# Giving one of two PSUM evictions of every step to VectorE in a graph network kernel

## The chip, the core and the metric

The kernel runs on one core of one Trainium2 chip. The metric is the device time of one execution in microseconds (us), lower is better. The engines are PE (TensorE), DVE (VectorE), ACT (ScalarE), POOL (GpSimd) and SP (SyncE, which only issues transfers here). Each runs its own instruction list in order and meets the others through semaphores.

## What is computed

A graph of 6250 nodes and 206250 edges with 128 features a node. Two blocks, each `x = layernorm(x + block(x))`. The first block is two mean-aggregating layers. The second, which matters here, is three relational convolutions:

```python
def rgcn_conv(x, src, dst, etype, W, root, bias):
    seg = dst * R + etype                       # R = 5 relations
    agg = segment_sum(x[src], seg, n * R)       # mean over a node's edges of each relation
    agg = where(cnt > 0, agg / maximum(cnt, 1), 0)
    return einsum('nrd,rdk->nk', agg.reshape(n, R, -1), W) + x @ root + bias
```

## The kernel before

The three convolutions are `v` = 0, 1, 2 in `conv_tensor`, `conv_scalar`, `conv_vector`, `conv_pool` and `conv_sync`. In convolution 0 all edges are handled by gathering: a *group* is 4 tiles of 128 edges. For each group POOL issues four indirect transfers (L1395) that fetch the source rows into one of 6 buffers of `messages`; DVE makes a one-hot matrix (`onehots`, L1666, four groups ahead); PE multiplies the two (L1408, 12 matmuls, and L1412, 4 small ones) into one of two PSUM banks and counts `group_psum`; DVE adds the bank to ring sums (`add`, L1687 and L1688). POOL may fill a buffer again once the group that used it is counted in `group_psum`.

Convolutions 1 and 2 treat part of the nodes by dense matmuls, and for that they need 0/1-count matrices in HBM (`relations_d`). These are built during convolution 0, beside the gathering. 672 *couples* are built, one in each half of a tick. A tick is one group and two half ticks, and Python loops unroll `for half in range(plan.end)` in the same order on each engine. In each half, for couple `j = couple_at(half) = half - 6`:

- PE: `build(j)` makes two slices (25 and 24 node tiles wide), each by two matmuls into a bank of its own (L1428), and counts `rel_psum` once a slice. Before slice `n` it waits for `rel_evicted[n] >= j`: each slice has one bank, so the slice of the couple before must have been read out.
- ACT: `evict(act, n, j)` for n = 0 and 1 copies each bank (128 x 500 and 128 x 480 fp32) to fp8 in `stage` (L1557). Each 8 couples fill one of two halves of `stage`, and then `store_stage` sends it to HBM with two transfers (L1569) from ACT's queue.
- DVE: `dense_onehots(b)` makes four pairs of one-hot operands (L1675, L1676) in each even half, one batch for two couples.

In the order of a half, PE does `group` (even halves), `build`, then a step of `finish`; ACT does the two evictions, then a step of `finish`; DVE does `onehots`, `add`, `dense_onehots` (even halves), then `dense_out` (not in convolution 0) and a step of `finish`.

`finish` turns the sums of a *window* of 256 nodes into the next layer's rows, spread over 12 halves; there are 25 windows, and 20 of them fall while couples are built. All begin at an odd half. DVE's step 0 is `scale` (L1727, two multiplications, and L1734, two memsets); PE's step 1 multiplies by the weights (L1495, L1496, L1493, L1497), with six small transfers of SP in between (L1305); PE's steps 3 and 6 are L1502 and L1473; DVE's steps 5, 7, 8, 10 are the splitting of rows (L1744, L1749), with ACT's L1579 and L1583 between them.

Convolution 1 begins to load the built matrices after all of this, so the build decides nothing later in the kernel but through the length of convolution 0.

Of the kernel before, what the change touches and what calls it, by code (L numbers as in the profile page):

```python
# [77 lines left out]
COUPLES = DENSE_PAIRS // 2  # L78
STAGE_COUPLES = STAGE_PAIRS // 2
EMB_ROWS = (RELATIONS + 1) * NODE_TYPES  # L80
SLICE_TILES = (25, 24)
SLICES = len(SLICE_TILES)
# [94 lines left out]
def resnorm_gnn(nc, a, out):  # L177
# [27 lines left out]
    with ctx:  # L205
# [746 lines left out]
        def sage_scalar(act, keep_span, keep_rel):  # L952
# [69 lines left out]
            for s in range(SLOTS):  # L1022
                for u in range(TICKS + 1):
                    if (s, u) in SPANS_AT:
                        keep_span(SPANS_AT[s, u])
                    if (s, u) in RELS_AT:
                        keep_rel(RELS_AT[s, u])
                    if s < CHUNKS and 1 <= u <= units_of(s):
                        i = units_before(s) + u - 1
                        for n in (2 * i, 2 * i + 1):  # L1030
                            evict(n)
                    if 0 <= s - 2 < len(TASKS) and u < TICKS:
                        finish(s - 2, u)
                if s == CHUNKS + 4:
                    act.wait_ge(emb_psum, 1)
                    for n in range(3):
                        cols = slice(n * 512, min((n + 1) * 512, RELATIONS * WIDE))
                        act.copy(emb_1[0:NODE_TYPES, cols], bank[BUILD_BANKS[n]][0:NODE_TYPES, 0:cols.stop - cols.start])
                    act.copy(emb_root[:, :], bank[BUILD_BANKS[3]][0:NODE_TYPES, 0:WIDE]).then_inc(emb_kept, 1)
# [167 lines left out]
        rel_hot_made, rel_psum, stage_out = sem("rel_hot_made"), sem("rel_psum"), [sem(f"stage_out{n}") for n in range(2)]  # L1207
        rel_evicted = [sem(f"rel_evicted{n}") for n in range(SLICES)]
# [14 lines left out]
        couple_at = lambda half: half - 2 * (REL_TICK + 1)  # L1223
# [321 lines left out]
                    for step in plan.steps_at(half):  # L1545
                        dense(v, step)

        def evict(act, n, j):

            u, m = divmod(j, STAGE_COUPLES)  # L1550
            act.wait_ge(rel_psum, j * SLICES + n + 1)
            if m == 0 and u >= 2:
                act.wait_ge(stage_out[u % 2], 16 * SLICES * (u // 2))
            rows = slice(RELATIONS * SLICE_FIRST[n], RELATIONS * (SLICE_FIRST[n] + SLICE_TILES[n]))
            from_bank = bank[REL_BANKS[n]][:, 0:4 * SLICE_TILES[n] * RELATIONS].rearrange("p (q c d) -> p c q d", q=2, d=2)
            to = stage[:, u % 2, rows, 4 * m:4 * m + 4].rearrange("p c (q d) -> p c q d", q=2)
            act.copy(to, from_bank, saturate=False).then_inc(rel_evicted[n], 1)  # L1557

        def conv_scalar(act):
            def store_stage(u):  # L1560
                c, s = divmod(u, CHUNK_STAGES)
                for n in range(SLICES):
                    act.wait_ge(rel_evicted[n], (u + 1) * STAGE_COUPLES)
                for n in range(SLICES):
                    width = SLICE_TILES[n] * STAGE_NODES
                    first = SLICE_FIRST[n] * CHUNK + s * width
                    rows = slice(RELATIONS * SLICE_FIRST[n], RELATIONS * (SLICE_FIRST[n] + SLICE_TILES[n]))
                    of_part = stage[:, u % 2, rows, :].rearrange("p (r h) d -> p r (h d)", r=RELATIONS).bitcast(bf16)
                    act.dma_start(relations_d[c, :, :, first // 2:(first + width) // 2], of_part).then_inc(stage_out[u % 2], 16)  # L1569
# [75 lines left out]
            for v in range(CONVS):  # L1645
                plan = PLANS[v]
                for half in range(plan.end):
                    if v == 0:
                        j = couple_at(half)
                        if 0 <= j < COUPLES:  # L1650
                            for n in range(SLICES):
                                evict(act, n, j)
                            if j % STAGE_COUPLES == STAGE_COUPLES - 1:
                                store_stage(j // STAGE_COUPLES)
                    if half in plan.step_at:
                        finish(v, *plan.step_at[half])

        def conv_vector(vec):
            step = step_of(vec)

            def onehots(i):
                g = i - GROUPS_BEFORE[conv_of(i)]
                if i >= MESSAGES:
                    vec.wait_ge(group_psum, i - MESSAGES + 1)
                shape = [P, GROUP, GROUP_COLS // 2, 2]
                vec.tensor_tensor(group_hot[:, i % MESSAGES, :, :].rearrange("p k (c t) -> p k c t", t=2),  # L1666
                                  iota16[:, 0:GROUP_COLS].rearrange("p (c t) -> p c t", t=2).unsqueeze(1).broadcast_to(shape),
                                  group_code[:, g * GROUP:(g + 1) * GROUP, :].unsqueeze(2).broadcast_to(shape), ALU.is_equal).then_inc(group_hot_made, 1)

            def dense_onehots(b):  # L1670
                if b >= 2:
                    vec.wait_ge(rel_psum, (b - 1) * SLICES * BATCH // 2)
                for m in range(BATCH):

                    vec.tensor_scalar(lo_dense_hot[:, b % 2, m, :], iota16[:, :], lo_dense[:, b * BATCH + m:b * BATCH + m + 1], None, ALU.is_equal)  # L1675
                    op = vec.tensor_scalar(rel_hot[:, b % 2, m, :], iota_rel[:, :], rel_dense[:, b * BATCH + m:b * BATCH + m + 1], None, ALU.is_equal)  # L1676
                op.then_inc(rel_hot_made, 1)

            def add(v, g):
                i = GROUPS_BEFORE[v] + g  # L1680
                base = vec.value_load(base_i[0:1, g:g + 1], min_val=0, max_val=(RING - 1) * RELATIONS)
                vec.wait_ge(group_psum, i + 1)
                if i:
                    vec.wait_ge(sums_added, i)
                from_bank = bank[SUM_BANKS_G[i % 2]]
                if v == 0:
                    vec.tensor_tensor(type_sums[:, ds(base, GROUP_COLS)], type_sums[:, ds(base, GROUP_COLS)], from_bank[0:NODE_TYPES, TYPE_COLS:TYPE_COLS + GROUP_COLS], ALU.add)  # L1687
                vec.tensor_tensor(sums[:, ds(base, GROUP_COLS)], sums[:, ds(base, GROUP_COLS)], from_bank[:, 0:GROUP_COLS], ALU.add).then_inc(sums_added, 1)  # L1688

            def dense_out(v, k):  # L1690

                K = TASKS_BEFORE[v] + k
                c, r = PLANS[v].tasks[k]
                vec.wait_ge(dense_marks, marks_of(v, (k + 1) * SLICES - 1))
                vec.wait_ge(inverse_of_in[K % 2], 16 * (K // 2 + 1))
                if v == 2 and k >= 2:
                    vec.wait_ge(part_psum, k - 1)
                to = relation_acc[:, c, :] if v == 1 and r == 0 else dense_scaled[:, K % 2, :]
                vec.tensor_tensor(to, bank[DENSE_BANKS[K % 2]][:, 0:CHUNK], inverse_of[:, K % 2, :], ALU.mult).then_inc(dense_kept, 1)
                if v == 1 and r:  # L1700
                    vec.wait_ge(dense_kept, K + 1)
                    step(vec.tensor_tensor(relation_acc[:, c, :], relation_acc[:, c, :], dense_scaled[:, K % 2, :], ALU.add))
# [134 lines left out]
            for v in range(CONVS):  # L1837
                plan = PLANS[v]
                if v == 1:
                    vec.wait_ge(table_psum, NODE_TILES)  # L1840
                for half in range(plan.end):
                    if half % 2 == 0 and half < plan.half_ticks:
                        i = GROUPS_BEFORE[v] + half // 2
                        if i + LEAD < GROUPS_BEFORE[CONVS]:
                            onehots(i + LEAD)
                        add(v, half // 2)
                    if v == 0 and half % 2 == 0 and 0 <= half // 2 - REL_TICK < REL_BATCHES:
                        if half // 2 == REL_TICK:
                            vec.wait_ge(dense_codes_in, 32)
                        dense_onehots(half // 2 - REL_TICK)  # L1850
                    if half - 1 in plan.task_end:
                        dense_out(v, plan.task_end.index(half - 1))
                    if half in plan.step_at:
                        finish(v, *plan.step_at[half])
# [324 lines left out]
```

## Time and profile before

| | us |
|---|---|
| median of 3 executions | 7092.94 (7089.3 to 7098.52) |
| profiled execution, its own time | 7098.52 |
| its span, first to last instruction | 7096.7 |
| stretch in which couples are built and evicted | 1534 to 3791, 2257 |

The profile is of one execution. It lists for each engine when instructions start and how long they take, and what ended each idle time ("issue" is nothing the profile shows, "remote" a releaser that it could not name). Starts of matmuls are recorded and their ends are modelled.

### The profile page before, as it was taken

To read this page: it belongs to the slowest core of one execution; us is meant where nothing else is said; L and a number is where in the kernel's file an instruction comes from. 1 tells how busy PE (TensorE), PEld (TensorE's weight loads), DVE (VectorE), ACT (ScalarE), POOL (GpSimd) and SP (SyncE) were. 2 spreads that over 40 slices of the span, in tenths; PEclk is the share of its full clock that TensorE was granted. 3 is DMA by queue.
4 is the path that set the end of the run, shared out by engine and by line. 5 is a ranking of instruction groups with operands and counts; after the bars stand their busy time and mean duration, and the time that the engine had idled before them with its cause. 6 is when DMAs were issued, how large, how long until landed. Compare 5 with 4: busy or idle time off the path is not lost.

```text
span 7096.7 us, 95103 instructions
## 1 busy us (share of the span) xinstructions
PE 4971.0 (70%) x35932; PEld 3112.6 (44%) x35932; DVE 2473.6 (35%) x7467; ACT 1346.1 (19%) x3057; POOL 3633.1 (51%) x3575
## 2 busy tenths in 40 slices
PE   2777789955565655556554348888888788888888
PEld 1544556633333333334333234444444445454554
DVE  5766761124444444444443221111112211111112
ACT  2544440013333333333331000000000000000000
POOL 4000000046666666666666646666666566666665
PEclk6888889977776777777777669999999899999999
DMA  2222216533434334343343234545545444444443
GB/s 76 98 115 89 89 70 236 218 125 104 118 106 120 114 104 117 105 125 110 105 117 96 76 127 138 170 141 169 166 137 169 160 130 145 144 141 140 142 138 105
DMA packets 428468, 904.12 MB, mean 127 GB/s; under 512 B 71170, under 2 KB 335116, under 8 KB 406124
## 3 DMA queue, kind: packets, MB, share of 16 engines
q0 software_dynamic: 169216, 348.44, 18.1%
q1 hardware_dynamic: 129028, 454.04, 17.7%
q10 hardware_dynamic: 129768, 95.53, 4.3%
q8 instruction: 289, 4.73, 0.3%
q14 instruction: 167, 1.37, 0.1%
HBM read 692.22 MB, written 205.05 MB: 126 GB/s over the span
## 4 chain that ended last, share of the span: by engine, by line
PE 43%; another core or an unknown queue 12%; issue 10%; DVE 6%; ACT 4%; SPq 1%; DMA 1%; ACTq 1%; DVEq 1%; POOL 0%; POOLq 0%
PE bank L1450 23%; PE bank L1408 7%; PE bank L1428 5%; ACT stage L1557 4%; PE bank L1473 2%; PE bank L1412 2%; PE bank L1495 2%; DVE scaled L1727 1%; SPq L1305 1%; DVE type_scaled L1727 1%; ACTq L1569 1%; DMA type_scaled<-node_hot 1%; DVE rel_hot L1676 1%; PE bank L1521 1%
## 5 line engine op out<-in xcount | busy, mean ns | idle before, releaser
L1395 POOL DMA_INDIRECT messages<-table,src_rows x2552 | 2645.8, 1037 | 1466.8 <-issue 691.2
L1450 PE MATMUL bank<-slices,pieces 128*128 128x384 fp8e4 x10290 | 1981.0, 338 | 350.8 <-issue 338.0
L1450 PEld LDWEIGHTS bank<-slices,pieces 128*128 128x128 bf16 x10290 | 991.9, 101 | 1186.1 <-issue 681.4
L1395 POOL DMA_INDIRECT messages<-table,rel_rows x940 | 902.8, 960 | 552.8 <-issue 252.4
L1428 PE MATMUL bank<-rel_hot,lo_dense_hot 128*128 128x240 bf16 (+1 forms) x2688 | 571.7, 330 | 759.1 <-ACT stage L1557 459.5
L1688 DVE TENSOR_TENSOR sums<-sums,bank 128x120 f32 x873 | 236.3, 271 | 2284.9 <-remote 1823.4
L1408 PE MATMUL bank<-group_hot,messages 128*128 128x120 bf16 x10476 | 843.2, 240 | 254.9 <-issue 121.4
L1557 ACT CAST stage<-bank 128x500 fp8e4<-128x500 f32 x1344 | 713.9, 574 | 1503.6 <-PE bank L1428 824.8
L1408 PEld LDWEIGHTS bank<-group_hot,messages 128*128 128x128 bf16 x10476 | 755.9, 112 | 374.9 <-issue 213.6
L1377 POOL IOTA iota_rel_i<- 128x490 int32 x1 | 1.4, 1396 | 1354.2 <-DMA table<-typed_rows 1354.2
L1428 PEld LDWEIGHTS bank<-rel_hot,lo_dense_hot 128*128 128x128 bf16 x2688 | 196.7, 106 | 1065.3 <-ACT stage L1557 612.2
L1687 DVE TENSOR_TENSOR type_sums<-type_sums,bank 3x120 f32 x403 | 107.5, 267 | 1527.1 <-remote 876.1
L877 PE MATMUL bank<-adjacency,x_pieces 128*128 128x384 bf16 (+1 forms) x2499 | 486.6, 337 | 0.0
L975 ACT CAST adjacency<-bank 128x400 bf16<-128x400 f32 x784 | 391.9, 503 | 442.6 <-PE bank L853 437.2
L1676 DVE TENSOR_SCALAR rel_hot<-iota_rel,rel_dense 128x490 bf16<-128x490 f16 x1344 | 452.3, 337 | 0.0
L853 PE MATMUL bank<-q_hot,lo_hot 128*128 128x100 bf16 x3136 | 231.5, 222 | 265.1 <-DVE rd_hot L1057 255.8
L877 PE MATMUL bank<-adjacency,h_pieces 128*128 128x384 bf16 (+1 forms) x2499 | 398.9, 320 | 0.0
L1666 DVE TENSOR_TENSOR group_hot<-iota,group_code 128x480 bf16<-128x480 f16 x873 | 348.2, 399 | 1.6
L853 PEld LDWEIGHTS bank<-q_hot,lo_hot 128*128 128x128 bf16 x3136 | 193.8, 105 | 341.8 <-DVE rd_hot L1057 255.4
L1675 DVE TENSOR_SCALAR lo_dense_hot<-iota,lo_dense 128x128 bf16<-128x128 f16 x1344 | 337.6, 251 | 0.1
L877 PEld LDWEIGHTS bank<-adjacency,h_pieces 128*128 128x128 bf16 x2499 | 238.4, 98 | 151.8 <-issue 3.8
L1495 PE MATMUL bank<-scaled,w 128*128 128x256 f32 (+1 forms) x500 | 214.3, 612 | 116.0 <-DVE type_scaled L1727 100.2
(250 smaller groups left out, 3444.5 us busy)
## 6 DMA issues: line engine op xcount, KB each, us to landing
slices<-relations_d SPq DMA_DIRECT2D x70, 1200.0 KB
slices<-relations_d SPq DMA_DIRECT2D x70, 1152.0 KB
adjacency_d<-adjacency SPq DMA_DIRECT2D x15, 4704.0 KB, 14.5
adjacency<-adjacency_d SPq DMA_DIRECT2D x15, 4704.0 KB, 15.0
relations_d<-stage ACTq DMA_DIRECT2D x84, 500.0 KB
messages<-table,src_rows POOLq DMA_INDIRECT x2552
relations_d<-stage ACTq DMA_DIRECT2D x84, 480.0 KB
inverse<-inverse_d SPq DMA_DIRECT2D x52, 640.0 KB
```

The source lines that it names most:

```text
L853: mm = pe.matmul(to[:, m * PAIR_COLS:(m + 1) * PAIR_COLS], lo_hot[:, i % 2, pair, :], q_hot[:, i % 2, pair, :], start=True, stop=True)
L877: mm = pe.matmul(bank[SUM_BANKS[k % 2]][:, 0:cols], pieces[:, h, piece, :], adjacency[HALF[c]][:, h, 0:cols], start=(m == 0), stop=(m == N ...
L975: act.copy(to, pairs).then_inc(evicted, 1)
L1395: pool.indirect_dma_start(messages[:, i % MESSAGES, t, 0:ROWS[v]], None, GATHERED[v], bass.IndirectOffsetOnAxis(ap=rows[:, e:e + 1], axis= ...
L1408: mm = pe.matmul(to[:, 0:GROUP_COLS], messages[:, i % MESSAGES, t, piece * P:(piece + 1) * P], group_hot[:, i % MESSAGES, t, :], start=(t ...
L1428: mm = pe.matmul(bank[REL_BANKS[n]][:, q * width:(q + 1) * width], lo_dense_hot[:, b % 2, m + q, :], hot, start=True, stop=True)
L1450: mm = pe.matmul(bank[DENSE_BANKS[K % 2]][:, 0:CHUNK], pieces[M % PIECE_RING][:, tile % PIECE_TILES, piece * P:(piece + 1) * P], slice_of_ ...
L1495: pe.matmul(to[half], w1[:, r, f_cols[half]], scaled[:, r, 0:cols], start=(r == 0), stop=False)
L1557: act.copy(to, from_bank, saturate=False).then_inc(rel_evicted[n], 1)
L1666: vec.tensor_tensor(group_hot[:, i % MESSAGES, :, :].rearrange("p k (c t) -> p k c t", t=2), iota16[:, 0:GROUP_COLS].rearrange("p (c t) -> ...
L1675: vec.tensor_scalar(lo_dense_hot[:, b % 2, m, :], iota16[:, :], lo_dense[:, b * BATCH + m:b * BATCH + m + 1], None, ALU.is_equal)
L1676: op = vec.tensor_scalar(rel_hot[:, b % 2, m, :], iota_rel[:, :], rel_dense[:, b * BATCH + m:b * BATCH + m + 1], None, ALU.is_equal)
```

## The change

The eviction of slice 1 of each couple moves from ACT to DVE, as `tensor_copy` of the same 480 fp32 columns; slice 0 stays on ACT. DVE evicts the slice 1 of the couple built in the half before (`couple_at(half - 1)`), after its one-hots of that tick and ahead of its step of `finish`. ACT's `store_stage` is issued three halves later than before. All waits (`rel_psum`, `stage_out`, `rel_evicted`) stay as they are and go with the instruction.

```diff
@@ evict
-        def evict(act, n, j):
+        def evict(engine, n, j):
             u, m = divmod(j, STAGE_COUPLES)
-            act.wait_ge(rel_psum, j * SLICES + n + 1)
+            engine.wait_ge(rel_psum, j * SLICES + n + 1)
             if m == 0 and u >= 2:
-                act.wait_ge(stage_out[u % 2], 16 * SLICES * (u // 2))
+                engine.wait_ge(stage_out[u % 2], 16 * SLICES * (u // 2))
...
-            act.copy(to, from_bank, saturate=False).then_inc(rel_evicted[n], 1)
+            if n == 0:
+                engine.copy(to, from_bank, saturate=False).then_inc(rel_evicted[n], 1)
+            else:
+                engine.tensor_copy(to, from_bank, saturate=False).then_inc(rel_evicted[n], 1)
@@ conv_scalar
-                            for n in range(SLICES):
-                                evict(act, n, j)
-                            if j % STAGE_COUPLES == STAGE_COUPLES - 1:
-                                store_stage(j // STAGE_COUPLES)
+                            evict(act, 0, j)
+
+                        if j - 3 >= 0 and (j - 3) % STAGE_COUPLES == STAGE_COUPLES - 1 and j - 3 < COUPLES:
+                            store_stage((j - 3) // STAGE_COUPLES)
@@ conv_vector
                         dense_onehots(half // 2 - REL_TICK)
+                    if v == 0 and 0 <= couple_at(half - 1) < COUPLES:
+                        evict(vec, 1, couple_at(half - 1))
                     if half - 1 in plan.task_end:
                         dense_out(v, plan.task_end.index(half - 1))
```

## Rows read from the trace of the kernel before

**Rows 1.** The page: span, busy time and share of each engine.
```profile
span 7096.7 us, 95103 instructions
PE 4971.0 (70%) x35932; PEld 3112.6 (44%) x35932; DVE 2473.6 (35%) x7467; ACT 1346.1 (19%) x3057; POOL 3633.1 (51%) x3575
```

**Rows 2.** The building stretch: busy time of each engine (instructions), granted clock, DMA share.
```profile
1534.00:3791.00 2257.00, 1331.89 (x9021) 845.67 (x9020) 1040.47 (x3942) 779.95 (x1523) 1463.36 (x1345) 0.73 0.39 111
```

**Rows 3.** Waits in that stretch: engine, line, waited for, total us, times, longest.
```profile
ACT stage L1557 <- PE bank L1428: 824.8, 450, 19.1
DVE type_sums L1687 <- remote: 658.0, 120, 14.0
PEld bank L1428 <- ACT stage L1557: 612.2, 453, 9.9
```

**Rows 4.** Lines in that stretch: count, duration ns min/median/max, first and last start.
```profile
L1688 DVE TENSOR_TENSOR sums<-sums,bank x336: 258/259/281, 1534.1 to 3788.9; 128x120 f32 x168
L1727 DVE TENSOR_TENSOR scaled<-sums,inverse x20: 2343/2446/2495, 1641.9 to 3753.8; 128x1280 f32<-128x1280 f32 x20
L1395 POOL DMA_INDIRECT messages<-table,src_rows x1345: 944/950/5451, 1533.0 to 3790.1; - x193
```

**Rows 5.** Timeline, PE late by the others' view: start, duration, line, [idle before].
```profile
2607.75 0.56 PE L1412 MATMUL bank<-group_hot,messages 128*3 128x120 bf16 x4
...
2608.83 0.56 ACT L1557 CAST stage<-bank 128x480 fp8e4<-128x480 f32 x1 [2.03 <-PE bank L1428]
...
2609.44 0.39 PE L1428 MATMUL bank<-rel_hot,lo_dense_hot 128*128 128x240 bf16 x2 [0.60 <-issue]
2609.68 0.95 POOL L1395 DMA_INDIRECT messages<-table,src_rows  x1 [0.30 <-issue]
...
2612.61 0.27 DVE L1687 TENSOR_TENSOR type_sums<-type_sums,bank 3x120 f32 x1 [5.84 <-remote]
2612.74 0.96 POOL L1395 DMA_INDIRECT messages<-table,src_rows  x1 [2.11 <-remote]
```

**Rows 6.** Timeline of one tick while POOL had been quiet.
```profile
2678.06 0.37 PE L1412 MATMUL bank<-group_hot,messages 128*3 128x120 bf16 x4
...
2678.58 0.27 DVE L1687 TENSOR_TENSOR type_sums<-type_sums,bank 3x120 f32 x1 [4.98 <-PE bank L1412]
2678.71 0.96 POOL L1395 DMA_INDIRECT messages<-table,src_rows  x1 [3.03 <-PE bank L1412]
...
2680.11 0.79 PE L1408 MATMUL bank<-group_hot,messages 128*128 128x120 bf16 x12
...
2680.64 0.80 DVE L1749 TENSOR_TENSOR table_rows<-rest_w,table_rows 128x640 bf16<-128x640 f32 x1
2680.83 0.37 PE L1412 MATMUL bank<-group_hot,messages 128*3 128x120 bf16 x4
...
2682.67 0.26 DVE L1687 TENSOR_TENSOR type_sums<-type_sums,bank 3x120 f32 x1
```

**Rows 7.** DVE and ACT operations that read PSUM, by shape: count, busy us, mean ns, idle.
```profile
L1557 ACT CAST stage<-bank 128x480 fp8e4<-128x480 f32 x672 | 381.3, 567 | 117.1 <-PE bank L1428 68.3 <-remote 32.5 <-issue 12.9
L1744 DVE TENSOR_TENSOR rest_w<-bank,table_rows 128x384 f32<-128x384 f32 x49 | 26.9, 548 | 22.3 <-ACT table_rows L1579 19.6 <-issue 0.5
L1744 DVE TENSOR_TENSOR rest_w<-bank,table_rows 128x256 f32<-128x256 f32 x49 | 20.0, 408 | 0.0
L618 DVE CAST base_i<-bank 1x403 int32<-1x403 f32 x1 | 0.6, 554 | 0.0
```

**Rows 8.** Timeline of one window's first steps: multiplications, transfers' landing, first and last `add`.
```profile
2643.78 2.41 DVE L1727 TENSOR_TENSOR type_scaled<-type_sums,inverse 3x1280 f32<-3x1280 f32 x1
2646.25 4.11 PE L1495 MATMUL bank<-scaled,w 128*128 128x256 f32 x10 [3.20 <-DVE type_scaled L1727]
2650.02 0.26 DVE L1688 TENSOR_TENSOR sums<-sums,bank 128x120 f32 x1
...
2651.89 0.39 DVE L1666 TENSOR_TENSOR group_hot<-iota,group_code 128x480 bf16<-128x480 f16 x1
...
2655.23 1.22 PE L1493 MATMUL bank<-type_scaled,emb 18*128 18x256 f32 x2 [4.44 <-DMA type_scaled<-node_hot]
...
2663.65 0.26 DVE L1688 TENSOR_TENSOR sums<-sums,bank 128x120 f32 x1
...
2665.57 1.13 PE L1502 MATMUL bank<-h_wide,w_root 128*128 128x256 f32 x4 [1.72 <-ACT h_wide L1598]
...
2670.55 0.26 DVE L1688 TENSOR_TENSOR sums<-sums,bank 128x120 f32 x1
...
2673.43 3.95 PE L1473 MATMUL bank<-w,h_wide 128*128 128x384 f32 x8 [0.88 <-DVE rest_w L1744]
...
2678.77 0.26 DVE L1688 TENSOR_TENSOR sums<-sums,bank 128x120 f32 x1
```

## The prediction

> **What bounds the kernel now.** First the page, for the shares of the engines over the whole span: PE 70%, POOL 51%, DVE 35%, ACT 19% [rows 1]. No engine is full, so I read next where the changed instructions run. They all lie in the stretch in which couples are built, 1534 to 3791, and there PE is busy 1332 of 2257 us, POOL 1463, DVE 1040, ACT 780 [rows 2]. Still none is full: this stretch is bounded by waits. The list of waits says which: ACT's evictions wait 824.8 us for the builds, PE's builds wait 612.2 us for the evictions, and DVE's `add` waits 658.0 us for something the profile could not name [rows 3]. Two engines that wait for each other are a chain of hand-overs, and its price is latency, not throughput.
>
> A tick is the distance of two `add`s: 336 of them begin between 1534.1 and 3788.9, 335 distances, 6.73 us each. Windows begin every (3753.8 - 1641.9) / 19 = 111.2 us, which is 16.5 ticks [rows 4].
>
> Two timelines then show what a tick is made of. In the first [rows 5] PE's group ends at 2608.31 (2607.75 + 0.56), yet DVE, which waits for nothing but that group, starts at 2612.61, and POOL at 2612.74. ACT's eviction of 2608.83 too was 2.03 us idle, for a matmul recorded before. So PE's results become visible up to 4.3 us after the recorded end. POOL issued gathers until 2610.63 (2609.68 + 0.95), and the results came 1.9 us after it stopped. In the second [rows 6] the group ends at 2678.43, POOL has been quiet for 3.03 us, and DVE starts 0.15 us later. The next group ends at 2681.20, 2.5 us after POOL took up again, and its `add` comes at 2682.67, 1.3 us after the prompt 0.15. I read this as: while POOL issues gathers, PE's completions are held back, and come once POOL pauses. POOL pauses when its 6 buffers are full. Why it is so no row says; the prediction uses only that it is.
>
> POOL's own floor for a tick is four gathers of 0.95 us with 0.30 between them [rows 4 and 5], 5.0 us. Against 6.73, that is near.
>
> **The change, part by part.**
>
> *Removed from ACT:* 672 evictions of 0.567 us [rows 7], 381 us of busy time. ACT was busy 780 of 2257 us [rows 2], so this is worth only what it takes off the chain. There it is the second half of ACT's pair, at most 0.57 us a hand-over.
>
> *Added to DVE:* 672 copies of 480 columns, PSUM to SBUF. No row has one. Nearest are DVE's PSUM-reading rows: 256 columns 408 ns, 384 columns 548 ns, a slope of 1.09 ns a column, hence 548 + 96 x 1.09 = 653 ns for 480; the cast of 403 columns at 554 ns gives 554 + 77 x 1.09 = 638 [rows 7]. A lower bound is the 554 ns of the 403-column cast, an upper one 0.8, the 640-column subtraction of [rows 6]. I take 0.65: one input less than the subtraction, but the same place to read from. 437 us more in all brings DVE to 1477 of 2257 us: not full. ACT's row for the same work is 0.57, so the copy itself is 0.08 dearer; the end points cost -0.1 and +0.15 us twice a tick, 336 times, -67 to +100 us.
>
> The Trainium skill ("VectorE: DVE Perf Modes", the section on the TRN2 errata) gives a PSUM-to-SBUF operation as 120 + columns cycles at 0.96 GHz on VectorE and 172 + columns at 1.2 GHz on ScalarE. For 480 columns its estimate is 625 ns and 543 ns; ACT's row, 567, lies near it, and by its figure the sum below would be about 17 us lower.
>
> *The new place in DVE's order.* This is the large term. DVE does the copy of couple `2g - 1` in half `2g`, behind `add(g)` and `dense_onehots`. PE cannot build slice 1 of half `2g` without it, and cannot reach group `g + 1` without building slice 1 of half `2g + 1`, which needs the next copy. So the chain of a tick becomes closed:
>
> - group `g` visible to the last one-hot's successor on DVE: 2678.43 to 2680.64 [rows 6], 2.2 us (two adds and eight one-hots);
> - first copy 0.65;
> - to PE and its slice-1 matmuls: eviction end 2609.39, matmuls 2609.44 to 2609.83 [rows 5], 0.44;
> - second copy 0.65, again 0.44;
> - group `g + 1`, 16 matmuls: 2680.11 to 2681.20, 1.09 at the fast clock [rows 6]. The granted clock of the stretch is 0.73, so half of the time is at 1.2 GHz, where the same columns take twice as long, at most 2.2, mean some 1.6.
>
> Sum 5.5 at the fast clock, 6.5 at the slow, 6.0 between them, with no result held back. Before, the same chain was group, first eviction, second build: `add` and the one-hots lay beside it, and the cover was complete. Now 2.2 us of them are in it.
>
> *Held results.* POOL gets leave for four gathers when group `g` becomes visible and issues for 5.0 us. The completion of slice 1 in half `2g` falls at 3.3 us, into that burst, and that of the next group at 6.0, just after it. I charge 0.7 once: [rows 6] shows 1.3 for a result in the burst, and 0 after POOL's quiet. So a plain tick is 6.7 us; bounds 5.5 (fast clock, nothing held) and 7.5 (1.3 late, and 0.2 more copy).
>
> *Windows.* Three ticks carry a window's heavy steps; by the `add`s at 2650.02, 2663.65, 2670.55 and 2678.77 they last 13.6, 6.9 and 8.2 us, 28.75 together [rows 8]. In the first, DVE's copy comes behind `scale`, its memsets, the adds and one-hots, at about 2651.9, so slice 1 is built at 2653.0 and L1495 starts then and not at 2646.25. Its first run needs 4.11 us [rows 8] and two matmuls more, an estimated 4.6, to 2657.6; before, PE waited for the transfers until 2655.23 anyway. Cost 2.4. In the second, L1502 may start after the first copy, 2663.3 + 3.3 = 2666.6 and not 2665.57: 1.0. In the third, L1473 waits for two copies with `rest_w` in between (0.55 + 0.41 [rows 7], say 0.9), 2670.2 + 4.8 = 2675.0 and not 2673.43: 1.6. Together 5.0, making 33.8. A null cost here would need these steps to lie behind something else as late, and none of the rows has that; double is the other bound.
>
> *`store_stage` three halves later, and ACT's queue.* The two transfer issues now hold up only slice 0. A stage half is filled again 8 halves after its last couple, so 5 halves, some 16 us, remain for the store. I cost it at nothing; if it did not land in time, DVE's copy would wait, and `add` behind it.
>
> **The sum.** A period of a window is 33.8 + 13.5 x 6.7 = 124.2 us, was 111.2: +13 us. 336 ticks are 20.4 periods: +265 us. On the profiled execution's own 7098.5 us that is 7364; the median of the runs shown lies 5.6 below that execution, so 7358. Every 0.1 us of a plain tick is 27.5 us of the time, and the change breaks even at a plain tick of (111.2 - 33.8) / 13.5 = 5.73 us.
>
> **The rivals.**
>
> 1. *Faster: POOL's pauses free the results.* Each tick POOL now pauses, since it is ahead of PE. If that makes every completion prompt and PE is mostly at the fast clock, a plain tick is 5.5, a period 33.8 + 74.3 = 108.1, and the time 7093 - 3.1 x 20.4 = 7030. For it: the prompt row after POOL's quiet [rows 6], and 658 us of DVE waits that would vanish [rows 3]. Against it: the burst still covers the first 5.0 us of every tick, and the clock of 0.73 [rows 2]. It decides below 5.73. Chance 0.15.
> 2. *No change: POOL's pace.* A plain tick stays near 5.7 to 5.8, POOL's 5.0 and a pause; 7093. Chance 0.06.
> 3. *Much slower: both results held.* If slice 1 of half `2g` becomes visible only when POOL's burst has landed, 5.2 + 1.9 us after the tick's start [rows 5], the rest of the chain (0.65, 0.44, 1.6) follows: a plain tick of 9.8, period 166, +1120 us, 8210. Against it: in [rows 6] a result 2.5 us into the burst was 1.3 late and not 4. Chance 0.06.
> 4. *POOL pays.* If DVE's copies hold POOL up for their 0.65 us each, its 5.0 become 6.3, and a plain tick with its pause about 7.6: +510 us, 7605. The gathers in [rows 6] last 0.96 beside DVE's work. Chance 0.05. The Trainium skill ("SBUF — State Buffer", who interferes with whom) has a VectorE instruction with at most one SBUF input and no 2-port mode not contend with GpSimd; by that, a copy out of PSUM costs POOL nothing.
>
> **The numbers.** The likeliest, 0.68: a closed chain through DVE, 6.2 to 7.5 a plain tick, 7220 to 7580, centre 7358. The range that holds 8 in 10 leaves out the faster part of rival 1 below and rival 3 above: 7060 to 7700. Faster by over 0.2% (14 us, about what a measurement can tell from no change) 0.15, within it 0.06, slower 0.79.
>
> **What would show it.** In the profile after: ticks of 6.5 to 7 us with little scatter, where before they alternate; PE's builds waiting for a DVE line, not an ACT one, for over 800 us in the stretch; DVE copies of 0.65; DVE's `add` waiting less for "remote"; the stretch of builds 2500 us long and not 2257; everything after it unchanged. I am wrong if completions of PE turn prompt, or if the copy takes much less than 0.6 us; or if the stretch after the build takes up time.

## The result and the profile after

The kernel after takes 7380.0 us (median of 4, 7373.5 to 7383.0), the kernel before 7095.4; the ratio is 1.0401, 95% interval 1.0383 to 1.0419. It is slower by 4.0%, 285 us. The forecast was 7358.

The page after: the span, the engines, and the lines of the builds and of the two evictions.

```profile
span 7382.3 us, 95103 instructions
PE 5100.1 (69%) x35932; PEld 3189.8 (43%) x35932; DVE 2881.2 (39%) x8139; ACT 1023.3 (14%) x2385; POOL 3605.2 (49%) x3575
...
L1428 PE MATMUL bank<-rel_hot,lo_dense_hot 128*128 128x240 bf16 (+1 forms) x2688 | 651.6, 362 | 1093.3 <-DVE stage L1560 1013.5
...
L1558 ACT CAST stage<-bank 128x500 fp8e4<-128x500 f32 x672 | 387.1, 576 | 2117.6 <-PE bank L1428 1992.0
...
L1560 DVE CAST stage<-bank 128x480 fp8e4<-128x480 f32 x672 | 434.1, 646 | 184.6 <-PE bank L1428 182.2
```

Against [rows 1], ACT has lost 323 us of work and DVE gained 408; neither was or is full. The new line L1560 lasts 0.646 us in the mean. ACT's remaining eviction now waits 1992 us for PE: the engine that was relieved is simply idle.

The stretch of the builds, by the windows view (columns as in [rows 2]), then its waits (engine, line, waited for, total, times, longest):

```profile
1534.00:4067.00 2533.00, 1458.26 (x9039) 923.60 (x9037) 1446.23 (x4616) 458.85 (x852) 1444.66 (x1346) 0.64 0.35 99
```

```profile
ACT stage L1558 <- PE bank L1428: 1992.0, 605, 18.1
PEld bank L1428 <- DVE stage L1560: 1227.9, 519, 9.6
PE bank L1428 <- DVE stage L1560: 1013.5, 519, 9.3
DVE type_sums L1690 <- PE bank L1412: 874.3, 312, 9.9
POOL messages L1395 <- PE bank L1412: 771.9, 319, 14.3
```

The stretch has grown from 2257 to 2533 us, and that is 276 of the 285 us. PE's builds waited for ACT's eviction [rows 3]; they now wait for DVE's. `add` waited 658 us for an unnamed releaser before [rows 3] and waits 6 us for one now. The granted clock fell from 0.73 [rows 2] to 0.64.

One plain tick of the timeline after (start, duration, engine, line, [idle before <- releaser]; weight loads and other rows left out at the dots):

```profile
2727.20 0.27 DVE L1690 TENSOR_TENSOR type_sums<-type_sums,bank 3x120 f32 x1 [2.15 <-PE bank L1412]
2727.33 0.96 POOL L1395 DMA_INDIRECT messages<-table,src_rows  x1 [1.46 <-PE bank L1412]
...
2729.28 0.64 DVE L1560 CAST stage<-bank 128x480 fp8e4<-128x480 f32 x1
...
2729.97 1.00 PE L1428 MATMUL bank<-rel_hot,lo_dense_hot 128*128 128x240 bf16 x4 [2.39 <-DVE stage L1560]
...
2730.59 0.66 DVE L1560 CAST stage<-bank 128x480 fp8e4<-128x480 f32 x1 [0.68 <-PE bank L1428]
...
2731.31 0.58 PE L1428 MATMUL bank<-rel_hot,lo_dense_hot 128*128 128x240 bf16 x2 [0.34 <-DVE stage L1560]
...
2731.68 1.41 PE L1408 MATMUL bank<-group_hot,messages 128*128 128x120 bf16 x12
...
2733.02 0.56 PE L1412 MATMUL bank<-group_hot,messages 128*3 128x120 bf16 x4
...
2733.72 0.27 DVE L1690 TENSOR_TENSOR type_sums<-type_sums,bank 3x120 f32 x1 [2.15 <-PE bank L1412]
```

The chain can be read off: `add` at 2727.20, 2.08 us of DVE's adds and one-hots, copy, build, copy, build, group, and `add` again at 2733.72, 6.52 us later. Between PE's last group matmul (2733.58) and `add` lie 0.14 us: nothing is held back.

**A measure used below.** From each trace I took, for the stretch of builds, the distance of windows (a *period*, 16.5 ticks), and inside it the tick that contains `scale`, the three ticks after it, and the mean of the rest (*plain*). *Lateness* is the sum over the 336 groups of the time from the recorded end of the last L1412 matmul to the second `add`, less the 0.335 us that it takes when prompt. A late `add` does not always mean a late result: DVE may still be busy with other work. So the column *DVE idle* counts only the part, beyond the prompt 0.14 us, in which DVE had nothing else to do and waited for the group.

| kernel | period | scale tick | three ticks | plain tick | lateness | DVE idle | clock |
|---|---|---|---|---|---|---|---|
| before | 111.1 | 10.9 | 27.4 | 5.83 | 812 | 601 | 0.73 |
| after | 124.7 | 12.7 | 31.5 | 6.44 | 153 | 12 | 0.64 |

### The profile page after: what moved, and what is told of

It reads as the page before. It is cut to its first block, busy times and chain, and to the rows that moved or that the text cites. A ratio compares the mean times of both kernels' runs of the same rounds, so it can differ in the third digit from the quotient of the medians.

```text
span 7382.3 us, 95103 instructions
## 1 busy us (share of the span) xinstructions
PE 5100.1 (69%) x35932; PEld 3189.8 (43%) x35932; DVE 2881.2 (39%) x8139; ACT 1023.3 (14%) x2385; POOL 3605.2 (49%) x3575
## 3 DMA queue, kind: packets, MB, share of 16 engines
q8 instruction: 289, 4.73, 0.3%
## 4 chain that ended last, share of the span: by engine, by line
PE 44%; DVE 18%; issue 8%; another core or an unknown queue 7%; DVEq 1%; DMA 1%; SPq 0%; ACT 0%; POOL 0%; POOLq 0%
PE bank L1450 22%; PE bank L1408 9%; PE bank L1428 5%; DVE rel_hot L1679 4%; DVE stage L1560 4%; DVE lo_dense_hot L1678 3%; PE bank L1412 2%; PE bank L1495 2%; PE bank L1473 2%; DVE sums L1691 1%; DVE scaled L1730 1%; DVE type_scaled L1730 1%; DVE sums L1737 1%; PE bank L1521 0%
## 5 line engine op out<-in xcount | busy, mean ns | idle before, releaser
L1428 PE MATMUL bank<-rel_hot,lo_dense_hot 128*128 128x240 bf16 (+1 forms) x2688 | 651.6, 362 | 1093.3 <-DVE stage L1560 1013.5
L1408 PE MATMUL bank<-group_hot,messages 128*128 128x120 bf16 x10476 | 911.3, 252 | 251.3 <-issue 132.9
L1408 PEld LDWEIGHTS bank<-group_hot,messages 128*128 128x128 bf16 x10476 | 817.7, 118 | 379.4 <-issue 227.4
L1428 PEld LDWEIGHTS bank<-rel_hot,lo_dense_hot 128*128 128x128 bf16 x2688 | 213.7, 111 | 1449.2 <-DVE stage L1560 1227.9
L1558 ACT CAST stage<-bank 128x500 fp8e4<-128x500 f32 x672 | 387.1, 576 | 2117.6 <-PE bank L1428 1992.0
L1560 DVE CAST stage<-bank 128x480 fp8e4<-128x480 f32 x672 | 434.1, 646 | 184.6 <-PE bank L1428 182.2
```

The lines of the kernel that those rows point to most:

```text
L1408: mm = pe.matmul(to[:, 0:GROUP_COLS], messages[:, i % MESSAGES, t, piece * P:(piece + 1) * P], group_hot[:, i % MESSAGES, t, :], start=(t ...
L1428: mm = pe.matmul(bank[REL_BANKS[n]][:, q * width:(q + 1) * width], lo_dense_hot[:, b % 2, m + q, :], hot, start=True, stop=True)
L1558: engine.copy(to, from_bank, saturate=False).then_inc(rel_evicted[n], 1)
L1560: engine.tensor_copy(to, from_bank, saturate=False).then_inc(rel_evicted[n], 1)
```

## The experiments

Times on different chips differ (the kernel before took 7037 to 7102 us in the medians beside these runs), so the ratios to before on the same chip are what is compared. All edits are to the kernel after unless it is said otherwise.

**The later store alone.** To the kernel before:

```diff
                             for n in range(SLICES):
                                 evict(act, n, j)
-                            if j % STAGE_COUPLES == STAGE_COUPLES - 1:
-                                store_stage(j // STAGE_COUPLES)
+                        if j - 3 >= 0 and (j - 3) % STAGE_COUPLES == STAGE_COUPLES - 1 and j - 3 < COUPLES:
+                            store_stage((j - 3) // STAGE_COUPLES)
```

> The kernel before with one part of the change: both evictions stay on ACT, and only store_stage is issued three halves later. Closed chain through DVE (my theory): the store was never in it, so 7095 us within 0.3%, ticks alternating as before. Rival (part of the 285 us comes from the later store, because a stage half is then refilled before it has landed): over 7150 us, and evictions that wait for a DMA.

Measured 7087.3 us beside 7101.7, ratio 0.9978 (0.9967 to 0.9988). The rival falls: the later store costs nothing; it even brings 0.2%.

**The same load, one copy out of the chain.**

```diff
                 for half in range(plan.end):
+                    if v == 0 and 0 <= couple_at(half - 1) < COUPLES:
+                        evict(vec, 1, couple_at(half - 1))
                     if half % 2 == 0 and half < plan.half_ticks:
...
                         dense_onehots(half // 2 - REL_TICK)
-                    if v == 0 and 0 <= couple_at(half - 1) < COUPLES:
-                        evict(vec, 1, couple_at(half - 1))
```

> The kernel after, but DVE's copy comes first in each half, ahead of one-hots and add. Same instructions and same load on each engine. Closed chain: one of the two copies of a tick leaves the chain (0.65 + 0.44 us for the first hand-over, while add and the one-hots stay ahead of the second), so at the slow clock 6.5 - 1.1 = 5.4 us a plain tick, to which some late completions come back; 5.6 to 6.2 a plain tick, 7080 to 7230 us. Rival (DVE's added 437 us of work as such, or the slower copy, costs the time, wherever it stands): 7350 to 7400 us.

Measured 7120.8 us, ratio 1.0025 (1.0016 to 1.0035); plain tick 5.95 us. Not one instruction was added or taken away against the kernel after, DVE is as busy (1449 us in the stretch against 1446), and 3.8 of the 4.0% are gone. DVE's load as such is no cause. The shorter chain shows in the ticks: 81 of the 238 plain ones last between 5.15 and 5.35 us (5.4 expected), where in the kernel after 168 of 238 last between 6.4 and 6.6. The others are longer, and DVE idle lateness is back at 237 us.

**The one-hots moved too.** As the last one, and:

```diff
-                    if v == 0 and half % 2 == 0 and 0 <= half // 2 - REL_TICK < REL_BATCHES:
+                    if v == 0 and half % 2 == 1 and 0 <= half // 2 - REL_TICK < REL_BATCHES:
```

> As e2_copy_first, and the eight one-hots of a tick move behind the copy of the odd half. Closed chain: between group and second copy only the two adds are left, so 5.4 - 1.7 = 3.7 us; the tick is then set by POOL's gathers (5.0 us and pauses) as before: 5.6 to 6.2 us a plain tick, 7020 to 7110 us. Rival (DVE's load as such): 7350 to 7400 us.

Measured 7032.8 us, ratio 0.9904 (0.9887 to 0.992), and once more on another chip:

> e3_onehots_odd once more, on the chip of e8 and e9: 7033 us within 0.3%.

Measured 6973.4 us beside 7037.2, outside the figure expected because on that chip the kernel before too is 0.9% faster than on the first one; the ratio is 0.9915 (0.989 to 0.9939), the same. A plain tick is 5.75 us and the three ticks of a window 23.7, where before had 5.83 and 27.4: this version beats both kernels, mostly by what it saves in these three ticks (its `scale` tick is 12.2, longer than the 10.9 of before).

**The one-hots moved alone.** The kernel after, with the dense one-hots in the odd half behind that half's copy, both copies at their places behind `add`.

> The kernel after with only the eight one-hots moved: to the odd half, behind that half's copy. The copy of the even half stays behind add. Closed chain: 1.7 us leave the chain, 6.5 - 1.7 = 4.8 us at the slow clock, under the 5.8 us at which POOL's gathers and late completions held the kernel before; so a plain tick of 5.7 to 6.0 us, 7040 to 7110 us. Rival (a copy in the chain behind add is what costs, as e2 gained 260 us by moving one): 7200 to 7300 us.

Measured 7036.2 us, beside 7037.2 for before on the same chip: ratio 1.0001 (0.999 to 1.0013). The rival falls. Plain tick 5.85 in the mean, and 56 of 238 lie between 4.73 and 4.93, where the bare chain was expected (4.8). So taking out either of the two, a copy (0.65 and its hand-over) or the one-hots (1.7 us), is enough to bring the chain under the pace that something else sets, and the 4% needed both in it.

**And `add` moved.** To `e3_onehots_odd`:

```diff
-                        add(v, half // 2)
+                        if v:
+                            add(v, half // 2)
+                    if v == 0 and half % 2 == 1 and half < plan.half_ticks:
+                        add(v, half // 2)
```

> e3_onehots_odd with add also moved into the odd half, behind its copy: nothing of DVE but the copies is between PE's matmuls. If the chain still sets part of e3's ticks: 7000 to 7025 us. If e3 is set by POOL's pace and late completions, which e5 without gathers points to: 7033 us as e3, within 0.3%.

Measured 6984.7 us, ratio 0.9937 (0.9914 to 0.996), beside 0.9915 (0.989 to 0.9939) for its parent on this chip. The time lies below both figures expected, which were made for the slower chip; the ratio is what tells. No gain: once the chain is short, shortening it more brings nothing.

**Both evictions on ACT, one-hots moved.** To `e1_store_later`, the one-hots' edit above.

> e1_store_later (both evictions on ACT) with the eight one-hots of a tick in the odd half, as in e3_onehots_odd, which took 7033 us. It tells how much of e3's gain over before (62 to 69 us) needs DVE's copy. If the gain is the shorter time between a window's steps on DVE, which the one-hots' new place gives alone: 7020 to 7050 us. If it is the eviction shared between two engines: 7085 us as e1_store_later.

Measured 7074.4 us beside 7100.8, ratio 0.9958 (0.9943 to 0.9973). It lies between the two figures. Of the 0.96% of `e3_onehots_odd`, some 0.2% come with the later store and 0.2% with the one-hots' place (the intervals of these two steps overlap, so the second is not clear of noise); the remaining 0.5% needed DVE's copy. So the change's idea was worth something, in another order.

**More in the chain.** A memset of a spare tile `spare`, 128 x 768 in fp8, ahead of each DVE copy, behind its waits:

```diff
+            if n:
+                engine.memset(spare[:, :], 0.0)
             if n == 0:
                 engine.copy(to, from_bank, saturate=False).then_inc(rel_evicted[n], 1)
```

> The kernel after with a memset of 128 x 768 of a spare tile ahead of each of DVE's 672 copies, behind its wait. By the two memset rows of before (1280 elements 1.12 us, 120 elements 0.16) a memset of 768 holds DVE for about 0.7 us. Closed chain: twice a tick in the chain, 2 x 0.6 to 0.7 x 336 = 400 to 470 us over the kernel after, 7780 to 7850 us, plain ticks of 7.8 us. Rival (the stretch is set by POOL or PE's clock, and DVE's copies lie beside it): under 7450 us.

Measured 7480.2 us, one run: neither figure. The trace shows why:

```profile
2739.03 0.22 DVE L1561 MEMSET spare<- 128x192 uint32 x1
2739.17 0.58 DVE L1565 CAST stage<-bank 128x480 fp8e4<-128x480 f32 x1
```

The memset ran as 192 words of four bytes, and the copy behind it starts 0.14 us later. The Trainium skill ("VectorE: DVE Perf Modes", zero memsets as uint32) says that a zero memset over elements of one byte can be issued at four bytes per element, and the trace agrees: 768 fp8 elements became 192. So the dose was about 0.14 us and not 0.65, and 672 x 0.14 = 94 us; measured were 100 over the kernel after, with a plain tick of 6.79, which is 0.35 longer for two of them. The size is rough, since the copy behind the memset is also shorter (0.58 us against 0.64). But nothing of the small delay was covered, and beside the chain it would have cost nothing. My figure for the dose was wrong; what the trace shows fits the chain.

**No gathers.** In convolution 0 POOL gathers only for its first 6 groups, and PE uses these rows for all others, so the sums of convolution 0 are not the reference's. Its other waits are as they were.

```diff
-                for g in range(PLANS[v].groups):
+                for g in range(PLANS[v].groups if v else MESSAGES):
...
-                pe.wait_ge(gathered[i % MESSAGES], 16 * GROUP * (i // MESSAGES + 1))
+                pe.wait_ge(gathered[i % MESSAGES], 16 * GROUP * (1 + len([k for k in range(GROUPS_BEFORE[1], i + 1) if k % MESSAGES == i % MESSAGES])))
```

With the kernel before:

> The kernel before, but POOL issues the gathers of convolution 0 for its first 6 groups only, and PE uses these rows for all groups (the sums of convolution 0 are not those of the reference). Late completions come from POOL's gathers (my reading): the lateness of groups, 812 us in sum in the stretch before, goes to almost nothing, and a plain tick falls from 5.8 to the bare chain of 2.8 to 3.4 us; the whole about 6300 to 6500 us. Rival (completions are late for another reason, the store of the stage or PE's clock): lateness stays, a plain tick over 5 us, over 6850 us.

With the kernel after:

> The kernel after with the same cut: gathers of convolution 0 for the first 6 groups only, the rows used for all groups (sums of convolution 0 not those of the reference). Closed chain through DVE: nothing in it waits for POOL, so a plain tick stays at 6.5 us at the slow clock and the whole at 7330 to 7390 us; 5.5 us and about 7080 if the clock should rise. Rival (POOL's pace of 5.0 us and its pauses set the tick after too): a plain tick of 3 to 5 us and under 6900 us.

Measured 6156.2 and 7157.0 us, one run each. The building stretch by the windows view, first of before without gathers, then of after without gathers:

```profile
1522.00:3050.00 1528.00, 1119.79 (x9032) 736.78 (x9030) 1032.66 (x3943) 764.47 (x1523) 0.00 (x0) 0.90 0.23 77
```

```profile
1523.00:4052.00 2529.00, 1467.99 (x9024) 929.11 (x9022) 1440.82 (x4614) 459.88 (x852) 0.00 (x0) 0.64 0.14 46
```

This is the sharpest pair. Before, without POOL, falls from 2257 to 1528 us, its plain tick from 5.83 to 3.11, its lateness from 812 to 226, and the part of it with DVE idle from 601 to 1; the clock rises to 0.90. What is left of the 226 is DVE's own work at the windows. After, without POOL, does not move: 2529 against 2533 us, plain tick 6.44 in both. One tick of it:

```profile
2740.49 0.66 DVE L1560 CAST stage<-bank 128x480 fp8e4<-128x480 f32 x1 [0.68 <-PE bank L1428]
...
2741.57 1.41 PE L1408 MATMUL bank<-group_hot,messages 128*128 128x120 bf16 x12
...
2743.61 0.27 DVE L1690 TENSOR_TENSOR type_sums<-type_sums,bank 3x120 f32 x1 [2.15 <-PE bank L1412]
```

The waits of 0.68 and 2.15 us are to the digit those with all gathers. So the kernel before is bound by POOL's gathers and what comes with them, late completions included (the cut takes away the issuing, the pace and the transfers together, and does not tell them apart), and the kernel after by its chain through DVE alone. Both totals lie below the figures expected, after without gathers by 173 us, because I had left out the groups behind the last build: POOL bounds them, and in the kernel after they take 388 us (4067 to 4455) with gathers and 175 (4052 to 4227) without, in the kernel before 384 and 176.

| experiment | ratio to before | plain tick | what is in the chain besides PE |
|---|---|---|---|
| after | 1.0401 | 6.44 | adds, one-hots, two copies |
| `e8_onehots_alone_odd` | 1.0001 | 5.85 | adds, two copies |
| `e2_copy_first` | 1.0025 | 5.95 | adds, one-hots, one copy |
| `e3_onehots_odd` | 0.9904 | 5.75 | adds, one copy |
| `e9_add_odd` | 0.9937 | (5.9) | one copy |

## Why the prediction came out, step by step

- *The closed chain* was the mechanism, and it held: one tick after is add, one-hots, copy, build, copy, build, group, and a move of either part out of it (`e2`, `e8`) takes the loss away, while a dose in it (`e4`) is paid in full.
- *Its terms, from one tick.* 2.2 us of adds and one-hots: 2.08 from `add` to the copy, and 0.14 ahead of it. Copy 0.65: 0.646 in the mean, though the 640-column row taken as upper bound reads no PSUM (`rest_w` and `table_rows` are in SBUF), so that part of the reading was no ground for it. Hand-overs, put at 0.44 each: the first is 0.67 (copy's end 2729.92 to the next copy at 2730.59), the second 0.43 (2731.25 to the group's start at 2731.68). Group, put at 1.6: 1.90 (2731.68 to 2733.58). With 0.14 behind it, 2.08 + 0.64 + 0.67 + 0.66 + 0.43 + 1.90 + 0.14 = 6.52.
- *The clock was mis-sized.* I put 6.0 us between a fast 5.5 and a slow 6.5. The engine was at the low level, 1.2 GHz, in most plain ticks (the group of the tick shown takes 1.90 us against 1.09 in [rows 6]; 71% of the stretch's groups take 1.85 to 1.95, against 38% before; granted clock 0.64), and the tick was 6.5. Why it stayed low is not shown by a run.
- *Held results: this term missed.* I charged 0.7 us a tick; it was nothing. DVE idle lateness fell from 601 to 12 us, and the second copy, whose release falls into POOL's burst, waits 0.68 us and no more, with gathers or without. The term rested on a misread row. The 1.3 us of [rows 6] were no held result: between the group's end at 2681.20 and `add` at 2682.67 DVE was busy itself.

```profile
2681.55 0.89 DVE L1744 TENSOR_TENSOR rest_w<-bank,table_rows 128x384 f32<-128x384 f32 x2
2682.35 0.40 DVE L1666 TENSOR_TENSOR group_hot<-iota,group_code 128x480 bf16<-128x480 f16 x1
```

In the trace before, groups that end in the first 5 us of a run of gathers, with DVE waiting, are 0.24 us late in the mean (81 groups); those that end later in a run are 3.8 us late (123). A term of 0.24 and not 0.7 could have been read from it.

- *Luck.* The prediction named prompt completions as a sign that it was wrong. That sign came, and the figure held all the same, as the clock was lower than it had allowed: 6.0 + 0.7 = 6.7 against 6.5. The two misses cancelled.
- *Windows.* The three ticks cost 4.1 us more (27.4 to 31.5), I had said 5.0, from a window of 28.75. The delay of the first step is as worked out: PE's L1495 starts 11.6 us after `scale` begins and not 4.8 (6.75 later forecast), L1493 16.4 and not 13.7 (2.4 forecast). But I counted the tick of `scale` itself as a plain one of 6.7, and it lasts 12.7 after and 10.9 before. So the period was 31.5 + 12.7 + 12.5 x 6.44 = 124.7 us, and mine 33.8 + 13.5 x 6.7 = 124.2: a near hit of a sum whose parts were off by -2, -3 and +6 us.
- *`store_stage` at nothing:* it was a gain of 0.2%. (The room for the store is 6 halves, not 5: a stage half is filled again 9 halves after its last couple.)
- *The rivals.* POOL's pauses did free the results (the premise of the first), and yet the time rose, as the chain stood at the slow clock. By the windows as measured it would have had to be under (111.1 - 31.5 - 12.7) / 12.5 = 5.35 us a plain tick, and not 5.73, so even its 5.5 at the fast clock would have gained nothing. The second fell with the plain tick of 6.44, above POOL's pace. The third and the fourth are excluded by `e6`: POOL takes no part, and its gathers have a median of 0.96 us in the stretch against 0.95.

## What to carry to other kernels

Moving work to an engine with free time is paid by its place in that engine's order, not by its length: 0.65 us of copying twice a tick cost 4.0% with adds and one-hots ahead of the copies. The same instructions brought 0.5% with one copy ahead of them and the one-hots behind the other. Ahead of such a move, write down what the waiting engine waits for, then what stands in front of that on its engine, then what that waits for; if the path comes back to the waiting engine, it is a loop, and its sum is the new floor of a step. Compare the sum with the floor that is there already (here 5.8 us), since only what exceeds it costs.

## What was not expected of the hardware

- PE's completions come late while POOL issues its gathers: with DVE idle 601 us in sum over 336 groups, up to 4.3 us in [rows 5], against 1 us without gathers in the same kernel. ACT's evictions show the same: 531 us of waits for "remote" in the stretch before, 6 after. What in the chip holds them is open; no run here tells it, nor whether it is the issuing or the transfers.
- The lateness comes with a POOL that runs on. Before, it issued up to 28 gathers without a pause of 0.5 us, and results were late beyond the first 5 us of such a run (3.8 us against 0.24). After, 304 of its 320 runs are of four gathers with a pause behind them (1.46 us in the tick shown), and results are prompt. `e2_copy_first` and `e8_onehots_alone_odd` lie between: longer runs came back, and 237 and 254 us with them.
- The clock went with the chain, and its length alone does not set it. PE was granted 0.90 without gathers (plain tick 3.1 us), 0.73 before (5.8) and 0.64 after (6.4). But `e8_onehots_alone_odd`, with the 5.85 us of before, was granted 0.66. Its ticks lie between 4.6 and 7.4 us, while those of before go from 2.5 to 16. Whether that evenness is the reason is not shown. The 16 matmuls of a group then take some 1.9 us where they take 1.1 at the higher level [rows 6].
